# A wait for all landings in front of every sixteenth scatter of token rows

## The edit

In front of scatters 0, 16, 32 and 48, GpSimd waits for the landing of all scatters issued so far, on each of the three semaphores. In front of the other scatters the wait is as before.

```diff
+BURST = 16
...
                 if i % (HB * TOPK) == 0:
                     pool.wait_ge(f_routed, 2 + 2 * (b // HB))
-                if b >= 3 and k == 0:
+                if i % BURST == 0:
+                    for r in range(3):
+                        if b > r:
+                            pool.wait_ge(l_sc[r], 64 * ((b + 2 - r) // 3))
+                elif b >= 3 and k == 0:
                     pool.wait_ge(l_sc[b % 3], 64 * (b // 3))
                 pool.indirect_dma_start(grid, bass.IndirectOffsetOnAxis(ap=f_to[:, b, k:k + 1], axis=0),
                                         X[:, b, :], None).then_inc(l_sc[b % 3], 16)
```

## The program it belongs to

```python
def _L1_ffn_ref(hidden_states, router_w, bias, gate_w, up_w, down_w, sh_gate_w, sh_up_w, sh_down_w):
    E, F = (16, 256)
    NG, TKG, K = (4, 2, 4)
    x = hidden_states.reshape(-1, D)
    topk_idx, tw = _route(x, router_w, bias)          # 4 of 16 experts for each token, and their weights
    combine = (jax.nn.one_hot(topk_idx, E, dtype=tw.dtype) * tw[..., None]).sum(1)
    h = jnp.einsum('td,edf->etf', x, gate_w)
    u = jnp.einsum('td,edf->etf', x, up_w)
    y = jnp.einsum('etf,efd->etd', jax.nn.silu(h) * u, down_w)
    routed = jnp.einsum('etd,te->td', y, combine)
    sh = jax.nn.silu(x @ sh_gate_w) * (x @ sh_up_w) @ sh_down_w
    return (routed + sh).reshape(hidden_states.shape)
...
x = _layernorm(x + _L1_xattn_ref(x, ctx_1024, ...))
x = _layernorm(x + _L1_ffn_ref(x, ...))
```

## The kernel as it stood

| what | before |
|---|---|
| time, median of 3 runs | 936.53 us (930.75 to 936.72) |
| the profiled execution's own time | 933.32 us |
| its span | 931.5 us |
| mean granted clock of TensorE | 0.98 |
| busy: PE, DVE, POOL, ACT | 854.0, 566.0, 435.4, 435.1 us |
| scatters into `grid` (line 943), busy on POOL | 64, 63.8 us |
| idle time of POOL in front of them | 22.9 us, 18.5 of it "issue" |
| stores into `ys` (line 994), busy on POOL | 79, 122.8 us |
| scatters run from, to | 577.8 to 661.5 us |
| loads of `grid` tiles issued from, to | 645.1 to 883.2 us |
| longest DMA piece of the ending chain, 560 to 760 us | `ys<-xs` at 621.73 us, 9.62 us |
| first `grid` load in the ending chain | at 645.05 us, 2.09 us |

### One profiled run, no edit

How to read it: one execution, slowest core, us unless ns; L and a number is a source line. 1 busy time by engine, 2 the same in 40 slices (tenths; PEclk the granted TensorE clock), 3 DMA queues, 4 the chain that set the end, 5 groups by cost and what they waited for, 6 DMA issues and landing times.

```text
span 931.5 us, 20069 instructions
## 1 busy us (share of the span) xinstructions
PE 854.0 (92%) x5868; PEld 611.8 (66%) x5869; DVE 566.0 (61%) x1656; ACT 435.1 (47%) x1123; POOL 435.4 (47%) x593
## 2 busy tenths in 40 slices
PE   5989589988998999999999888997999999999995
PEld 3666489865887888887777755554555555655553
DVE  2788538848126989888888998574333333333325
ACT  2466355544516777777777654210323232323224
POOL 4988412103034464534334322777645454445445
PEclk9999989998999999999999999998999999999998
DMA  8610111000039999981411100755555555555547
GB/s 304 210 48 6 34 30 36 27 15 12 24 104 306 281 315 322 268 236 70 171 36 36 36 36 15 276 207 181 127 93 82 90 84 93 82 88 87 91 59 256
DMA packets 86642, 113.50 MB, mean 122 GB/s; under 512 B 8224, under 2 KB 77600, under 8 KB 86048
## 3 DMA queue, kind: packets, MB, share of 16 engines
q1 hardware_dynamic: 71392, 90.49, 32.2%
q0 software_dynamic: 14448, 19.34, 12.7%
q10 hardware_dynamic: 720, 2.63, 0.8%
HBM read 48.40 MB, written 64.05 MB: 121 GB/s over the span
## 4 chain that ended last, share of the span: by engine, by line
PE 68%; DVE 14%; issue 5%; DMA 4%; ACT 4%; POOL 4%; SPq 0%; DVEq 0%; ACTq 0%; POOLq 0%
PE bank L1034 45%; PE bank L1047 7%; PE bank L1508 5%; PE bank L1481 3%; DVE arena L2412 3%; PE bank L1518 3%; DMA const<-in_const 1%; DMA ys<-xs 1%; DVE arena L2005 1%; POOL arena L889 1%; DMA ys<-arena 1%; PE bank L1378 1%; PE bank L1220 1%; DVE arena L2415 1%; PE bank L1149 1%
## 5 line engine op out<-in xcount | busy, mean ns | idle before, releaser
L1034 PE MATMUL bank<-arena 128*128 (+6 forms) x1344 | 423.2, 455 | 18.8 <-ACT arena L1669 8.5
L1034 PEld LDWEIGHTS bank<-arena 128*128 128x128 f32 (+1 forms) x1344 | 230.4, 191 | 132.8 <-issue 95.2
L994 POOL DMA_INDIRECT ys<-arena x79 | 122.8, 1555 | 118.6 <-DVE arena L2523 107.8
L2515 DVE SCALAR_TENSOR_TENSOR arena<-arena,bank 128x256 f32<-128x256 f32 x79 | 38.0, 482 | 146.4 <-ACT arena L1907 146.4
L1047 PEld LDWEIGHTS bank<-const,arena 128*128 128x128 f32 x572 | 69.6, 142 | 66.0 <-issue 57.5
L1907 ACT ACTIVATE arena<-bank 128x256 f32<-128x256 f32 x79 | 30.4, 385 | 174.4 <-PE bank L1034 174.4
L848 POOL TENSOR_TENSOR lr<-mv,const 128x1 f32<-128x1 f32 x48 | 9.2, 192 | 209.2 <-DVE mv L1956 209.2
L1867 ACT ACTIVATE arena<-arena 128x512 f32<-128x512 f32 x128 | 81.0, 632 | 52.8 <-DVE arena L2415 51.4
L1047 PE MATMUL bank<-const,arena 128*128 128x128 f32 x572 | 94.5, 279 | 5.8 <-DVE arena L2024 1.7
L2412 DVE TENSOR_REDUCE arena<-bank 128x4 f32<-128x512 f32 x128 | 86.7, 677 | 20.2 <-PE bank L1481 12.1
L2415 DVE TENSOR_TENSOR arena<-bank,arena 128x512 f32<-128x512 f32 x128 | 88.6, 692 | 4.4
(11 more groups left out here) (284 smaller groups left out, 1299.3 us busy)
## 6 DMA issues: line engine op xcount, KB each, us to landing
grid<-arena SPq DMA_DIRECT2D x1, 37264.0 KB, 134.3
arena<-in_f_w SPq DMA_DIRECT2D x18, 768.0 KB, 7.1
arena<-grid SPq DMA_DIRECT2D x79, 137.0 KB, 2.7
arena<-ys SPq DMA_DIRECT2D x8, 512.0 KB, 7.6
inT<-in_ctxT SPq DMA_DIRECT2D x30, 128.0 KB, 2.1
X<-in_x SPq DMA_DIRECT2D x1, 2048.0 KB
arena<-in_c_w SPq DMA_DIRECT2D x2, 1024.0 KB, 5.3
ys<-arena SPq DMA_DIRECT2D x1, 2048.0 KB, 10.3
```

Of the source, the lines that this page charges most:

```text
L994: pool.indirect_dma_start(ys, bass.IndirectOffsetOnAxis(ap=number, axis=0), s_y[t.ring(YR)], None, compute_op=ALU.add).then_inc(l_sy[t.rin ...
L1034: m = pe.matmul(o, lhs[k], rhs[k], start=k == 0, stop=k == n - 1)
L2515: dve.scalar_tensor_tensor(out=f_a[0][:, t.p * EF:(t.p + 1) * EF], in0=f_h[t.p], scalar=s_w[t.p], in1=bank[2 + t.p][:, EF:2 * EF], op0=ALU ...
```

## Measured

The kernel now needs 0.8% more time.

The kernel after takes 940.66 us in the median, the kernel before beside it 932.81 us. The ratio is 1.008, with a 95% interval of 1.0058 to 1.0103: 0.8% slower, or 7.5 us (0.008 x 932.81). The forecast was 936.5 us and no change. Two of the fifteen runs of after were in a slower state (1110.96 and 1735.13 us); the ratio is of the fast runs, without them.

The account below looks back on a forecast made before the run. TensorE, at 3.1 us per expert tile from 655 us on, sets the end; 5 us of waits less 4.4 us of slack leave a 0.6 us stall, some tenths come back: 0 to 1 us on 936.5, so 936.5 us, between 931.5 and 940.5.

Parts of the forecast that it names:

- which wait ends last: At the ninth tile: its load waits for the first store, queued behind the scatters; TensorE sets the end, GpSimd doesn't.
- 4.4 us of slack: At the ninth tile: its load was to land at 669.0 us, and TensorE turns to it at 673.39 us.
- the three waits make 5 us, perhaps 8: In front of scatters 16, 32 and 48: about 1.5 us each, 8 in all if one falls near 598 or 619 us.
- the median landing of 2.8 us: Scatters' time from issue to landing in the kernel before: 2.8 us median, 2.4 at least; used to price each wait.
- The longest landing of 6.4 us: Scatters' landings in the kernel before: 6.4 us at most from issue; used for the strongest way to slower.
- what a stall costs: TensorE at the ninth tile: 5 us of waits eat the slack and leave a stall of 0.6 us; the lag then closes.
- the gain by less traffic: Beside the shared expert's stores near 621 us, with 9.62 us of transfer in the chain: some tenths given back.
- The other side, as named: Strongest way to slower: three waits cost 15 us, TensorE stalls 11 us, time 947 us; slower by over 1%: 0.03.
- The forecast's way to slower: Every wait meets the 6.4 us landing: 15 us in all, an 11 us stall at the ninth tile, 947 us; chance 0.03.

## Looking back

### Why the prediction was wrong

The forecast was 936.5 us and no change, with 0 to 1 us to be lost; the measured times were 940.66 us against 932.81 us before, a ratio of 1.008 (1.0058 to 1.0103). The stated range ended at 940.5 us. The forecast started from 936.53 us, the median of three runs of the kernel before, which stood 3.7 us above the median of fifteen; so the 4.2 us between 936.5 and 940.66 make the miss look smaller than the change that was missed, 7.5 us.

**The main cause.** The waits delay GpSimd by 12.2 us, so that its first store of an expert result comes 11 us late, counted from the first scatter. The load of the ninth expert tile reuses a buffer and waits for that store, TensorE waits 5.35 us for the load, and works at half clock behind it: that one tile took 9.0 us more than usual in the profiled execution, and the kernels differ by 7.5 us. With all three waits kept, but the first five stores issued between the last scatters, GpSimd was delayed by 11.7 us and the kernel took 934.67 us, 1.0006 times the time before (0.9988 to 1.0024).

**Right: which wait ends last.** The forecast had it that GpSimd's delay costs nothing by itself, that it reaches TensorE through the store, the load of the ninth tile and nothing else, and that there are 4.4 us of slack. The path held. With the second wait left out the delay was 4.4 us, there was no stall at the ninth tile, and the ratio was 0.9992 (0.9971 to 1.0013). The slack is consistent with the trace but not measured by itself: with a delay of 12.2 us the load of the ninth tile started 10.9 us late, counted from the first scatter; TensorE itself came 1.1 us late to it, and 10.9 - 1.1 - 4.4 = 5.4 us are what it waited.

**Wrong, the step that failed: the three waits make 5 us, perhaps 8 where one falls on busy DMA engines.** Each wait was priced with the median landing of 2.8 us, less the 1.27 us between two scatters. The first and the third came to 2.1 and 2.9 us, as their landings took 3.10 and 3.36 us and the scatter behind them started 0.3 and 0.8 us after that. The second came to 7.2 us, on a landing of 7.62 us. The sum was 12.2 us, over twice the forecast, and past the 8 us that were allowed for busy engines. Three things were overlooked:
- The three landings aren't drawn at random from the 64. The second wait stands where the routing is done, and that same event lets SyncE issue three weight loads of 768 KB. With these loads, and the shared experts' stores queued behind them, held back until the scatters had landed, the second wait took 2.39 us and not 7.51.
- The waits aren't independent. Before the change the last scatter of the first half was issued 1.04 us ahead of the weight loads; in the kernel after, 0.95 us behind them. The first wait's 2.1 us do that. With the first wait left out, the time in front of scatter 32 was 2.43 us, ended by the routing, and the kernel took 934.42 us, a ratio of 0.9999 (0.9984 to 1.0014).
- The landings that bear on this place weren't in the numbers. The longest landing of 6.4 us belongs to scatters issued at 583 and 584 us. For the four issued at 619.74 to 624.52 us, beside the weight loads, the trace of the kernel before has no landing; the next, issued at 625.78, took 5.1 us.

**Mis-sized: what a stall costs.** Beyond the slack the forecast counted us for us. At the ninth tile a wait of 5.35 us made a step 9.0 us longer, as the granted clock fell to 0.50 behind it (eight matmuls in 5.48 us, where 2.8 is usual). The Trainium skill ("TensorE: Matmul & The Clock Gate", section "What's actually happening") has the engine at 1.2 GHz after it was idle and at 2.4 GHz once it has been busy; the trace agrees, with 0.50 to 0.52 from 683 to 690 us and 1.00 after that. By the forecast's own way of counting, a delay of 12.2 us less 4.4 of slack gives 7.8 us, close to the 7.5 measured; but that would have been luck, of a wait counted too long and a low clock left out.

**Not seen: the gain by less traffic.** A few tenths were to come back beside the shared experts' stores near 621 us. VectorE waited 5.7 us for them before and 5.1 after, in single executions that show no more than that this is small.

**The other side, as named.** The forecast's way to slower was that all three waits meet the longest landing, 15 us of delay and 947 us. One wait met a landing of 7.62 us, longer still, and with the other two at 2.1 and 2.9 us that was enough to pass the slack.

### What to carry to other kernels

Price a wait for a landing with the traffic that will be in flight at that very place, and ask what event starts that traffic: if the wait stands at the same event, it meets the longest landing and not the median. Compare the whole delay with the slack of the first reader behind it: 4.4 us were free, 12.2 us were not, and no loss clear of noise was left when the stores that others wait for were issued ahead of work that nobody waits for yet. When a stall on TensorE is forecast, add the low clock behind it: here 5.4 us of waiting cost 9.0.

### What was not expected of the hardware

- A scatter of 137 KB landed in 7.62 us beside 2.3 MB of weight loads that were issued 0.95 us ahead of it on another queue. For 2 us (624 to 626) no packet of the scatters' queue moved while the other took 41.2% and 96.5% of the DMA engines; then packets of both moved in each us from 626 to 631 (27.9% and 70.2% from 626 to 627 us). With the loads and the stores behind them held back, the same scatter landed in 2.5 us.
- The late landing is due to the scatter's data and not to its completion signal alone: the 0.28 MB that its queue moved from 626 to 631 us are the whole of the two scatters then in flight (137 KB each), and it landed at 631.32 us. Why no packet of them moved before 626 us isn't shown by any run here.
